# Attention scores of two heads issued as a pair from the two halves of the array's rows

## The chip, the cores and the metric

The kernel runs on one core of a Trainium2 chip. The metric is the device time of one execution in microseconds (us). The core has TensorE (PE in the rows; PEld is its weight load), VectorE (DVE), ScalarE (ACT), GpSimd (POOL) and SyncE (SP), which here only issues DMAs.

## The reference, cut to what matters

Two layers run over 32 sequences of 256 tokens with 128 features. The change touches only the second layer's attention, which has 16 heads of 8 features:

```python
qkv = x @ Wqkv_w.T + Wqkv_b                        # -> q, k, v of [32, 16, 256, 8]
scores = einsum('bhsd,bhtd->bhst', q, k) / sqrt(8)
scores = scores * exp(-abs(distance_decay) * dist)
out = einsum('bhst,bhtd->bhsd', softmax(scores), v)
x = x + (out @ out_w.T + out_b) + moe(x)           # x in moe and attention: the layer norm of x
```

`moe` is a mixture of 8 experts with a hidden size of 512, of which each token takes two; the kernel sorts the token rows by expert and works through them in tiles of 128 rows.

## The kernel before, in words

The first layer, the second layer norm and the routing take the first 565 us and are not touched. The last part (from line 1190 on) takes the 32 sequences one after the other, one batch each. A batch n is cut into 16 slots (`UNITS`), one for each head, and every engine has its program for a slot written out in `body`, in a fixed order. There are three kinds of batch: seven `FIRST` ones (attention alone, while GpSimd scatters the token rows by expert), 23 `MOE` ones (attention and six expert tiles each) and two `LAST_ONES` (attention, and the expert results added into `x`). The 23 are seen in the profile as 138 issues of the rows of an expert tile, six to a batch.

**Operands of the scores.** q and k are split into three bf16 parts each, so that the products of the six pairs of parts in `PAIRS` add up to nearly f32. The parts go to DRAM (line 1337) and come back (line 1345, `stack`) so that for each head the 6 x 8 = 48 rows that belong together lie on partitions 0 to 47 of `qst` and `kst`; the head is a block of 256 columns. `KZ = 96` rows are used in the multiplication, of which 48 to 95 are zeros. Each `stack` is 12 DMAs of 64 KB from SP's queue, issued a batch ahead.

**A head in slots.** In slot s TensorE issues two matmuls of 96 rows x 128 weight columns x 256 moving columns for head s (line 1519), into the PSUM bank `S_BANK[s % 2]`. VectorE multiplies them by the decay and takes row maxima (line 1757, two instructions and two reads of the maximum), writing `sc[s % 4]`. A subtraction of the maximum follows: on GpSimd in `MOE` batches (line 1814), on ScalarE and VectorE in the `FIRST` ones (lines 1589 and 1664), on GpSimd and ScalarE in the last. Two slots later TensorE transposes the head (`turn`, line 1481, four transposes), ScalarE takes the exponential (line 1583), and four heads at a time are multiplied with v (`values`, line 1489, 16 matmul instructions in 128x32 column tiles) in slots 2, 6, 10 and 14.

**Other work in the slots.** `SLOT_OPS` places small steps, which share one PSUM bank, `misc`, and so pass it on from one to the next by `misc_free`: v (slot 3), oT (slots 4, 8, 11, 15: transposes of the values, which VectorE then normalises, lines 1695 and 1697, in its next slot), aT (5), pr (7), nT (9), qk (12) and pv, the values. ScalarE evacuates nT, aT and pv (line 1563). `TILE_OPS` places the six expert tiles of a `MOE` batch: gu (gate and up, line 1459, 16 matmul instructions) in slots 0, 3, 5, 8, 10, 12, and yx (down product and the transposition of a later tile, lines 1466 and 1472, 9 instructions) in slots 4, 6, 9, 11, 13, 15. Between them ScalarE takes a tanh (line 1578), VectorE forms the hidden values (`hidden`, lines 1677 and 1679) and copies the results and the transposed rows (`yx_copy`, lines 1713 and 1714), and gu of a tile waits for such a copy and for the hidden values of the tile ahead of it.

**Order.** In a slot TensorE does: scores, turn of the head two back, the misc step, the expert step. VectorE does: what belongs to the misc step of the slot before, `yx_copy` of the slot before, the maxima of head s, `hidden` of a gu in the slot before, and then single steps (`rest_b` in slot 1, the copy `nin` in slot 4, the bias in slot 13, `rest_a` in slot 15). TensorE's wait ahead of the scores of head s is for the maxima of head s - 2, whose bank they take; VectorE's is for the scores of head s and for the turn of head s - 4, whose `sc` buffer it takes.

Of the kernel before, what the change touches and what calls it, by code (L numbers as in the profile page):

```python
# [4 lines left out]
F32 = mybir.dt.float32  # L5
# [7 lines left out]
P = 128  # L13
# [27 lines left out]
def build(nc, h, h_t, w_lr_t, att, wf_t, ln_gamma, ln_beta, w_gate_up, w_down, w_qkv_t, qk_bias, v_bias,  # L41
# [14 lines left out]
    with ctx:  # L56
# [1149 lines left out]
        PAIRS = [(0, 0), (0, 1), (0, 2), (1, 0), (1, 1), (2, 0)]  # L1206
        KZ = 96
        VW = 32
# [3 lines left out]
        def sbm(name, shape, dt=F32):  # L1212
            return ma.enter_context(nc.sbuf_tensor(name, shape, dt))
# [5 lines left out]
        qkp = sbm("qkp", [P, 3 * 2 * S], BF16)  # L1219
        qst = [sbm(f"qst{j}", [KZ, H1 * S], BF16) for j in range(2)]  # L1220
        kst = [sbm(f"kst{j}", [KZ, H1 * S], BF16) for j in range(2)]
        va = [sbm(f"va{j}", [P, 2 * H1 * VW]) for j in range(2)]
# [107 lines left out]
        with nc.Block() as block:  # L1330
            @block.sync
            def _(sp):
# [6 lines left out]
                def stack(k, j):  # L1339

                    sp.wait_ge(parts_out, (k + 1) * 16)
                    sp.sem_inc(sp_passed, 1)
                    for r, (a, b) in enumerate(PAIRS):
                        for s, dst, part in ((0, qst[j], a), (1, kst[j], b)):
                            sp.dma_start(dst[r * HD1:(r + 1) * HD1, :].rearrange("d (h n) -> d h n", n=S),
                                         parts_dram[j].rearrange("(h d) a s n -> a s d h n", d=HD1)[part, s])\
                              .then_inc(stacked, 16)

# [76 lines left out]
                for i in range(NW):  # L1425
                    sp.wait_ge(w_in[i], (MB * TPB // NW + 1) * 32)
                sp.wait_ge(stacked, NB * 16 * 2 * len(PAIRS))


            @block.tensor  # L1430
            def _(pe):
# [80 lines left out]
                def body(n, j, kind):  # L1512
                    tiles = kind == MOE
                    first = isinstance(n, int) and n == 0
                    pe.wait_ge(stacked, (n + 1) * 16 * 2 * len(PAIRS))
                    for s in range(UNITS):
                        pe.wait_ge(scored_max, n * UNITS + s - 1 + EARLY)
                        for i in range(QT):
                            mm = pe.matmul(S_BANK[s % 2][:, i * S:(i + 1) * S], qst[j][:, s * S + i * P:s * S + (i + 1) * P],  # L1519
                                           kst[j][:, s * S:(s + 1) * S], start=True, stop=True)  # L1520
                        mm.then_inc(scores, 1)
                        if s >= LAG or not first:
# [35 lines left out]
            def _(act):  # L1558
# [55 lines left out]
                for st in kst:  # L1614
                    act.activation(st[:, :].bitcast(F32), zero_tile[0:KZ, 0:1].broadcast_to((KZ, H1 * S // 2)),
                                   ACT.Copy).then_inc(stack_zeroed, 1)
# [15 lines left out]
            def _(dve):  # L1632
# [99 lines left out]
                def body(n, j, kind):  # L1732
                    tiles = kind == MOE
                    first = isinstance(n, int) and n == 0
                    for s in range(UNITS):
# [12 lines left out]
                        if tiles and (s or not (isinstance(n, int) and n == FREE)):  # L1748
                            for op, i in TILE_OPS.get((s - 1) % UNITS, []):
                                if op == "yx":  # L1750
                                    yx_copy(n if s else n - 1, i, j if s else 1 - j)
                        dve.wait_ge(scores, n * UNITS + s + 2)
                        dve.wait_ge(turned, n * UNITS + s - 3 + EARLY)
                        dve.sem_inc(dve_passed, 1)
                        for i in range(QT):
                            q = (s % 4) * QT + i
                            ins = dve.tensor_tensor_reduce(sc[s % 4][:, i * S:(i + 1) * S], S_BANK[s % 2][:, i * S:(i + 1) * S],  # L1757
                                                           decay[:, i * S:(i + 1) * S], 1.0, -3.0e38,
                                                           ALU.mult, ALU.max, rmx[:, q:q + 1])
                            ins.then_inc((max_first, scored_max)[i], 1)  # L1760
                        if kind == FIRST and s % 2:
# [164 lines left out]
```

## Time and profile before

| | |
|---|---|
| median of 3 runs | 1721.89 us (1721.54 to 1722.20) |
| the profiled execution | 1722.21 us, its span 1720.4 us |
| `FIRST` batches, from the first scores | 593.9 to 767.7 us, 7 batches |
| `MOE` batches | 767.7 to 1648.0 us, 23 batches |
| last two batches | 1648.0 to about 1711 us |
| TensorE busy over the span | 1402.4 us (82%) |
| VectorE, ScalarE, GpSimd busy | 1258.9, 730.4 and 879.5 us |

A time ahead of an operation is its start from the span's start. Matmuls are pipelined, so the duration of one (0.27 us) is longer than the distance to the next; what a group of them takes is read from its start to the start of the next group.

### The profile page before, as it was taken

How to read it: one execution, taken by the hardware profiler on the slowest of the kernel's cores; microseconds unless marked ns; L12 is line 12 of the kernel's file. 1: busy time of each engine (PE TensorE's matmuls, PEld its weight loads, DVE VectorE, ACT ScalarE, POOL GpSimd, SP SyncE). 2: the span in 40 equal slices, each digit the busy share in tenths (PEclk: the TensorE clock that was granted, in tenths of full speed). 3: DMA queues.
4: the chain of work that ended last, by engine and by line, in shares of the span. 5: the costliest groups of instructions: out<-in, count | busy, mean ns of one | idle time of the engine just before them, and what ended most of it. 6: DMA issues, size and time to landing. Idle time of an engine off the chain costs nothing.

```text
span 1720.4 us, 41466 instructions
## 1 busy us (share of the span) xinstructions
PE 1402.4 (82%) x10969; PEld 1129.6 (66%) x10970; DVE 1258.9 (73%) x4102; ACT 730.4 (42%) x1472; POOL 879.5 (51%) x1235
## 2 busy tenths in 40 slices
PE   8882666665664388889999999999999999999976
PEld 5671444443463255568888888888888888888854
DVE  5747999999847477777667777776776677767757
ACT  2212333333232288884444444444444444444445
POOL 0002666666610677635555555555555555555545
PEclk9777788878755599999999999999999999999988
DMA  6000000000030355465566655556666555555666
GB/s 216 1 1 0 1 0 0 0 0 0 1 83 0 79 98 99 96 119 142 130 133 140 141 131 128 134 137 130 132 132 147 125 137 128 136 137 127 138 160 215
DMA packets 145909, 165.85 MB, mean 96 GB/s; under 512 B 16304, under 2 KB 95984, under 8 KB 145680
## 3 DMA queue, kind: packets, MB, share of 16 engines
q1 hardware_dynamic: 137040, 146.72, 37.5%
q0 software_dynamic: 8768, 18.11, 3.8%
q14 instruction: 78, 0.64, 0.2%
q8 instruction: 23, 0.38, 0.1%
HBM read 128.83 MB, written 35.94 MB: 96 GB/s over the span
## 4 chain that ended last, share of the span: by engine, by line
PE 45%; DVE 9%; issue 6%; ACT 3%; DMA 2%; DVEq 1%; SPq 1%; POOL 0%; ACTq 0%; POOLq 0%
PE bank L1459 15%; PE bank L1481 8%; PE bank L1489 6%; PE bank L1466 5%; PE bank L1519 5%; DVE sc L1757 3%; PE bank L1438 2%; DVE hh L1677 2%; ACT sc L1589 1%; ACT pt L1583 1%; PE bank L1504 1%; PE bank L1442 1%; PE bank L1508 1%; DMA wdm<-moe_slot_rows 1%; DMA kst<-qk_parts 1%
## 5 line engine op out<-in xcount | busy, mean ns | idle before, releaser
L1814 POOL TENSOR_SCALAR sc<-sc,rmx 128x256 f32<-128x256 f32 x768 | 384.9, 512 | 409.3 <-DVE rmx L1757 407.0
L1757 DVE CUSTOM_DVE_ANT_0 sc<-bank,decay 128x256 f32<-128x256 f32 x1024 | 386.5, 419 | 263.5 <-PE bank L1519 261.2
L1583 ACT ACTIVATE pt<-bank 128x512 f32<-128x512 f32 x512 | 305.0, 596 | 251.0 <-PE bank L1481 240.7
L1481 PE MATMUL bank<-ident,sc 128*128 128x128 f32 x2048 | 317.0, 276 | 7.3 <-POOL sc L1814 5.2
L1459 PE MATMUL bank<-yx,wst 128*128 128x128 f32 x2208 | 276.1, 278 | 5.6 <-DVE yx L1714 5.6
L1459 PEld LDWEIGHTS bank<-yx,wst 128*128 128x128 f32 x2208 | 258.9, 192 | 24.0 <-DVE yx L1713 10.2
L1481 PEld LDWEIGHTS bank<-ident,sc 128*128 128x128 f32 x2048 | 242.7, 142 | 25.7 <-ACT pt L1583 7.6
L1519 PE MATMUL bank<-kst,qst 96*128 96x256 bf16 x1024 | 200.7, 278 | 26.4 <-DMA kst<-qk_parts 15.7
L867 PE MATMUL bank<-wgu,f_xqT 128*128 128x352 f32 x256 | 114.8, 607 | 85.9 <-DVE f_hq L686 84.9
L1578 ACT ACTIVATE hh<-bank 128x512 f32<-128x512 f32 x138 | 82.5, 598 | 235.3 <-PE bank L1459 235.3
L1466 PE MATMUL bank<-wdm,hh 128*128 x1104 | 150.5, 279 | 9.0 <-issue 9.0
L1829 POOL DMA_INDIRECT moe_slot_rows<-yx,xr x138 | 140.0, 1015 | 29.0 <-issue 25.8
L1466 PEld LDWEIGHTS bank<-wdm,hh 128*128 128x128 f32 x1104 | 133.9, 191 | 24.1 <-issue 24.1
L1489 PE MATMUL bank<-pt,va 128*32 128x256 f32 x2048 | 139.1, 389 | 9.0 <-ACT nT L1563 3.8
L1833 POOL DMA_INDIRECT moe_x_rows<-y,slot x128 | 124.4, 972 | 42.4 <-issue 42.1
L867 PEld LDWEIGHTS bank<-wgu,f_xqT 128*128 128x128 f32 x256 | 61.4, 252 | 123.0 <-issue 109.7
L1519 PEld LDWEIGHTS bank<-kst,qst 96*128 96x128 bf16 x1024 | 93.4, 100 | 72.7 <-DVE rmx L1757 25.2
L1589 ACT ACTIVATE sc<-sc,rmx 128x256 f32<-128x256 f32 x200 | 94.9, 503 | 43.7 <-DVE rmx L1757 43.1
L814 ACT ACTIVATE f_sg<-bank 128x704 f32<-128x704 f32 x32 | 24.3, 758 | 192.9 <-PE bank L867 192.9
L1679 DVE SCALAR_TENSOR_TENSOR hh<-hh,bank 128x512 f32<-128x512 f32 x138 | 94.8, 687 | 4.8
L639 POOL TENSOR_TENSOR f_x<-f_x 128x512 f32<-128x512 f32 x16 | 27.2, 1702 | 132.6 <-DVE f_x L634 132.6
L1677 DVE SCALAR_TENSOR_TENSOR hh<-hh,bank 128x512 f32<-128x512 f32 x138 | 94.2, 683 | 0.0
(272 smaller groups left out, 2185.8 us busy)
## 6 DMA issues: line engine op xcount, KB each, us to landing
wst<-in_w_gate_t_dram SPq DMA_DIRECT2D x141, 256.0 KB, 2.9
wst<-in_w_up_t_dram SPq DMA_DIRECT2D x141, 256.0 KB, 3.6
qk_parts<-qkp SPq DMA_DIRECT2D x32, 384.0 KB
qst<-qk_parts SPq DMA_DIRECT2D x192, 64.0 KB
kst<-qk_parts SPq DMA_DIRECT2D x192, 64.0 KB
xr<-moe_x_rows SPq DMA_DIRECT2D x144, 65.0 KB, 3.2
xT<-in_h_t_dram SPq DMA_DIRECT2D x8, 512.0 KB, 8.7
y<-moe_slot_rows SPq DMA_DIRECT2D x8, 512.0 KB, 16.9
```

What stands on the lines that cost most here:

```text
L867: mm = pe.matmul(bank[2 * g + k][:, 0:FI], xqT[j][:, k * P:(k + 1) * P], wgu[:, g * FI:(g + 1) * FI], start=True, stop=True)
L1459: mm = pe.matmul(b[:, c * P:(c + 1) * P], wst[i % NW][:, o:o + P], yx[(i - 2) % NY][:, D:2 * D], start=True, stop=True)
L1466: mm = pe.matmul(G_BANK[:, 0:D], hh[i % 2][:, c * P:(c + 1) * P], wdm[:, bass.ds(col + c * D, D)], start=(c == 0), stop=(c == HC - 1))
L1481: mm = pe.transpose(T_BANK[u % 2][:, c * S + i * P:c * S + (i + 1) * P], sc[u % 4][:, i * S + c * P:i * S + (c + 1) * P], ident[:, :])
L1489: mm = pe.matmul(misc[i * VW:(i + 1) * VW, 0:S], va[j][:, (c * H1 + g * HG + i) * VW:(c * H1 + g * HG + i + 1) * VW], pt[(g % 2) * HG + i] ...
L1519: mm = pe.matmul(S_BANK[s % 2][:, i * S:(i + 1) * S], qst[j][:, s * S + i * P:s * S + (i + 1) * P], kst[j][:, s * S:(s + 1) * S], start=Tr ...
L1583: act.activation(pt[u % (2 * HG)][:, :], T_BANK[u % 2][:, :], ACT.Exp, scale=-1.0).then_inc(exped, 1)
L1677: dve.scalar_tensor_tensor(hh[i % 2][:, :], hh[i % 2][:, :], 1.0, g_bank(i, j)[:, :], ALU.add, ALU.mult).then_inc(h_half, 1)
L1757: ins = dve.tensor_tensor_reduce(sc[s % 4][:, i * S:(i + 1) * S], S_BANK[s % 2][:, i * S:(i + 1) * S], decay[:, i * S:(i + 1) * S], 1.0, - ...
L1814: pool.tensor_scalar(sc[s % 4][:, i * S:(i + 1) * S], sc[s % 4][:, i * S:(i + 1) * S], -1.0, rmx[:, q:q + 1], ALU.mult, ALU.add).then_inc( ...
L1829: pool.indirect_dma_start(slot_rows[:, :], bass.IndirectOffsetOnAxis(ap=xr[j][i][:, D:D + 1].bitcast(U32), axis=0), yx[i % NY][:, 0:D], No ...
L1833: pool.indirect_dma_start(x_rows[:, :], bass.IndirectOffsetOnAxis(ap=slot[:, t:t + 1], axis=0), y[:, t * RW:(t + 1) * RW], None).then_inc( ...
```

## The change

The 48 rows of an even head now lie on partitions 0 to 47 and those of an odd head on 64 to 111, and `KZ` becomes 64: `qst` and `kst` are 128 partitions high and half as wide (8 blocks of 256 columns). In every even slot TensorE issues the four matmuls of heads s and s + 1, alternating between the two halves of the rows and the two banks; in odd slots it issues none. The wait ahead of them is now for the maxima of head s - 1. VectorE takes the maxima of heads s and s + 1 one behind the other in the even slot, and none in the odd one. `stack` issues 24 DMAs of 32 KB where it issued 12 of 64 KB, and the zeroing of `qst` and `kst` ahead of the first batch covers half as many columns.

```diff
--- before.py
+++ after.py
@@ -1204,7 +1204,8 @@
             return first + (list(BEFORE) if n == NB else [o for o in MISC_OPS if not unused(n, o)]).index(op)
 
         PAIRS = [(0, 0), (0, 1), (0, 2), (1, 0), (1, 1), (2, 0)]
-        KZ = 96
+        KZ = P // 2
+        assert len(PAIRS) * HD1 <= KZ
         VW = 32
 
         ma = ExitStack()
@@ -1217,8 +1218,8 @@
         nin = sbm("nin", [P, S])
         qk = sbm("qk", [P, 2 * S])
         qkp = sbm("qkp", [P, 3 * 2 * S], BF16)
-        qst = [sbm(f"qst{j}", [KZ, H1 * S], BF16) for j in range(2)]
-        kst = [sbm(f"kst{j}", [KZ, H1 * S], BF16) for j in range(2)]
+        qst = [sbm(f"qst{j}", [P, H1 // 2 * S], BF16) for j in range(2)]
+        kst = [sbm(f"kst{j}", [P, H1 // 2 * S], BF16) for j in range(2)]
         va = [sbm(f"va{j}", [P, 2 * H1 * VW]) for j in range(2)]
         sc = [sbm(f"sc{j}", [P, BANK]) for j in range(4)]
         pt = [sbm(f"pt{j}", [P, BANK]) for j in range(2 * HG)]
@@ -1342,9 +1343,10 @@
                     sp.sem_inc(sp_passed, 1)
                     for r, (a, b) in enumerate(PAIRS):
                         for s, dst, part in ((0, qst[j], a), (1, kst[j], b)):
-                            sp.dma_start(dst[r * HD1:(r + 1) * HD1, :].rearrange("d (h n) -> d h n", n=S),
-                                         parts_dram[j].rearrange("(h d) a s n -> a s d h n", d=HD1)[part, s])\
-                              .then_inc(stacked, 16)
+                            for k in range(2):
+                                sp.dma_start(dst[k * KZ + r * HD1:k * KZ + (r + 1) * HD1, :].rearrange("d (h n) -> d h n", n=S),
+                                             parts_dram[j].rearrange("(h k d) a s n -> a s k d h n", k=2, d=HD1)[part, s, k])\
+                                  .then_inc(stacked, 16)
 
                 def load_weights(k, t):
 
@@ -1424,7 +1426,7 @@
                         sp.wait_ge(x_in[(FREE + k) % 2][i], (MB + 2 - k) // 2 * 16)
                 for i in range(NW):
                     sp.wait_ge(w_in[i], (MB * TPB // NW + 1) * 32)
-                sp.wait_ge(stacked, NB * 16 * 2 * len(PAIRS))
+                sp.wait_ge(stacked, NB * 16 * 4 * len(PAIRS))
 
 
             @block.tensor
@@ -1512,13 +1514,17 @@
                 def body(n, j, kind):
                     tiles = kind == MOE
                     first = isinstance(n, int) and n == 0
-                    pe.wait_ge(stacked, (n + 1) * 16 * 2 * len(PAIRS))
+                    pe.wait_ge(stacked, (n + 1) * 16 * 4 * len(PAIRS))
                     for s in range(UNITS):
-                        pe.wait_ge(scored_max, n * UNITS + s - 1 + EARLY)
-                        for i in range(QT):
-                            mm = pe.matmul(S_BANK[s % 2][:, i * S:(i + 1) * S], qst[j][:, s * S + i * P:s * S + (i + 1) * P],
-                                           kst[j][:, s * S:(s + 1) * S], start=True, stop=True)
-                        mm.then_inc(scores, 1)
+                        if s % 2 == 0:
+                            pe.wait_ge(scored_max, n * UNITS + s + EARLY)
+                            for i in range(QT):
+                                for k in range(2):
+                                    at_k, o = slice(k * KZ, (k + 1) * KZ), s // 2 * S
+                                    mm = pe.matmul(S_BANK[k][:, i * S:(i + 1) * S], qst[j][at_k, o + i * P:o + (i + 1) * P],
+                                                   kst[j][at_k, o:o + S], start=True, stop=True)
+                                    if i == QT - 1:
+                                        mm.then_inc(scores, 1)
                         if s >= LAG or not first:
                             turn(n, s)
                         for op in SLOT_OPS.get(s, []):
@@ -1612,7 +1618,7 @@
                             split_a(n + 2)
 
                 for st in kst:
-                    act.activation(st[:, :].bitcast(F32), zero_tile[0:KZ, 0:1].broadcast_to((KZ, H1 * S // 2)),
+                    act.activation(st[:, :].bitcast(F32), zero_tile[:, 0:1].broadcast_to((P, H1 * S // 4)),
                                    ACT.Copy).then_inc(stack_zeroed, 1)
                 act.sem_inc(exped, EARLY)
                 act.sem_inc(subbed_low, EARLY)
@@ -1749,15 +1755,16 @@
                             for op, i in TILE_OPS.get((s - 1) % UNITS, []):
                                 if op == "yx":
                                     yx_copy(n if s else n - 1, i, j if s else 1 - j)
-                        dve.wait_ge(scores, n * UNITS + s + 2)
-                        dve.wait_ge(turned, n * UNITS + s - 3 + EARLY)
-                        dve.sem_inc(dve_passed, 1)
-                        for i in range(QT):
-                            q = (s % 4) * QT + i
-                            ins = dve.tensor_tensor_reduce(sc[s % 4][:, i * S:(i + 1) * S], S_BANK[s % 2][:, i * S:(i + 1) * S],
-                                                           decay[:, i * S:(i + 1) * S], 1.0, -3.0e38,
-                                                           ALU.mult, ALU.max, rmx[:, q:q + 1])
-                            ins.then_inc((max_first, scored_max)[i], 1)
+                        for u in (s, s + 1) if s % 2 == 0 else ():
+                            dve.wait_ge(scores, n * UNITS + u + 2)
+                            dve.wait_ge(turned, n * UNITS + u - 3 + EARLY)
+                            dve.sem_inc(dve_passed, 1)
+                            for i in range(QT):
+                                q = (u % 4) * QT + i
+                                ins = dve.tensor_tensor_reduce(sc[u % 4][:, i * S:(i + 1) * S], S_BANK[u % 2][:, i * S:(i + 1) * S],
+                                                               decay[:, i * S:(i + 1) * S], 1.0, -3.0e38,
+                                                               ALU.mult, ALU.max, rmx[:, q:q + 1])
+                                ins.then_inc((max_first, scored_max)[i], 1)
                         if kind == FIRST and s % 2:
                             subtract(n, s)
                         if tiles:
```

## Rows read from the trace of the kernel before

**Rows 1.** The page: busy time of the engines, and the group of the rows sent home.

```profile
PE 1402.4 (82%) x10969; PEld 1129.6 (66%) x10970; DVE 1258.9 (73%) x4102; ACT 730.4 (42%) x1472; POOL 879.5 (51%) x1235
...
L1829 POOL DMA_INDIRECT moe_slot_rows<-yx,xr x138 | 140.0, 1015 | 29.0 <-issue 25.8
```

**Rows 2.** Busy time by stretch: length, PE, PEld, DVE, ACT, POOL, clock, DMA.

```profile
640.00:660.00 20.00, 16.40 (x157) 11.24 (x150) 15.76 (x73) 17.99 (x42) 14.02 (x23) 1.00 0.49 93
...
1000.00:1040.00 40.00, 38.22 (x356) 32.24 (x354) 28.68 (x111) 17.46 (x32) 22.53 (x41) 1.00 0.60 134
```

**Rows 3.** Timeline of TensorE, scores of slots 0, 4, 8, 10, 12, 14, 0; columns: start, length, instruction.

```profile
996.66 0.38 PE L1519 MATMUL bank<-kst,qst 96*128 96x256 bf16 x2
...
1004.53 0.38 PE L1519 MATMUL bank<-kst,qst 96*128 96x256 bf16 x2
...
1014.38 0.38 PE L1519 MATMUL bank<-kst,qst 96*128 96x256 bf16 x2
...
1019.15 0.38 PE L1519 MATMUL bank<-kst,qst 96*128 96x256 bf16 x2
...
1024.67 0.39 PE L1519 MATMUL bank<-kst,qst 96*128 96x256 bf16 x2
...
1030.34 0.38 PE L1519 MATMUL bank<-kst,qst 96*128 96x256 bf16 x2
...
1034.62 0.38 PE L1519 MATMUL bank<-kst,qst 96*128 96x256 bf16 x2
```

**Rows 4.** The same timeline, slots 12 to 15.

```profile
1026.89 1.95 PE L1459 MATMUL bank<-yx,wst 128*128 128x128 f32 x16
1028.68 0.38 PE L1519 MATMUL bank<-kst,qst 96*128 96x256 bf16 x2
...
1030.56 0.60 PE L1481 MATMUL bank<-ident,sc 128*128 128x128 f32 x4
1031.09 1.07 PE L1489 MATMUL bank<-pt,va 128*32 128x256 f32 x16
1032.10 0.39 PE L1519 MATMUL bank<-kst,qst 96*128 96x256 bf16 x2
...
1032.76 0.38 PE L1504 MATMUL bank<-ident,ot 128*128 128x128 f32 x2
1033.52 1.15 PE L1466 MATMUL bank<-wdm,hh 128*128 x8 [0.37 <-issue]
```

**Rows 5.** Timeline of VectorE, slots 4 and 5.

```profile
1005.13 0.42 DVE L1757 CUSTOM_DVE_ANT_0 sc<-bank,decay 128x256 f32<-128x256 f32 x1 [0.94 <-PE bank L1519]
...
1005.82 0.68 DVE L1677 SCALAR_TENSOR_TENSOR hh<-hh,bank 128x512 f32<-128x512 f32 x1
```

**Rows 6.** Timeline of TensorE, slot 5: what it waits for.

```profile
1007.86 0.44 PE L1506 MATMUL bank<-ident,at 128*128 128x128 f32 x2 [0.63 <-DVE at L1697]
1008.55 2.02 PE L1459 MATMUL bank<-yx,wst 128*128 128x128 f32 x16 [0.26 <-DVE yx L1714]
```

**Rows 7.** Timeline of ScalarE, slot 11: the tanh of the gu in slot 10.

```profile
1022.99 0.60 ACT L1578 ACTIVATE hh<-bank 128x512 f32<-128x512 f32 x1 [1.57 <-PE bank L1459]
```

**Rows 8.** Timeline of VectorE, slots 11 and 12.

```profile
1024.09 0.68 DVE L1677 SCALAR_TENSOR_TENSOR hh<-hh,bank 128x512 f32<-128x512 f32 x1
...
1025.65 0.22 DVE L1697 TENSOR_TENSOR at<-bank,rz 128x64 f32<-128x64 f32 x1
```

**Rows 9.** Timeline of TensorE, slot 12.

```profile
1025.92 1.13 PE L1438 MATMUL bank<-nT,wqkv 128*128 128x256 f32 x4 [0.43 <-DVE at L1697]
```

**Rows 10.** The chain of waits ahead of the first batch; columns: start, length, what.

```profile
570.42 1.76 DVE qst L1790
...
583.30 10.54 DMA kst<-qk_parts
```

**Rows 11.** Timeline of SyncE's queue: the first and the last of a stack's 12 DMAs.

```profile
1006.58 0.33 SPq L1345 DMA_DIRECT2D qst<-qk_parts  x1
...
1011.63 1.03 SPq L1345 DMA_DIRECT2D kst<-qk_parts  x1
```

## The prediction

> **What bounds the kernel now.** I read the page first, for the shares of the engines [rows 1]: TensorE is busy 82% of the span, VectorE 73%. An average over unlike stages says little, so next the busy time by stretch [rows 2]: in a MOE batch TensorE is busy 38.22 of 40 us at a clock of 1.00 and VectorE 28.68; in a FIRST batch ScalarE is the fullest (17.99 of 20 us) and TensorE has 3.6 us in 20 free. 138 row issues, six to a batch, make 23 MOE batches [rows 1], so a microsecond in a MOE batch is 23 us in the kernel. Then the timelines of one such batch, engine by engine. From slot 0 to the next slot 0 it takes 1034.62 - 996.66 = 37.96 us [rows 3]. It is TensorE's own work but for a few places where it waits for VectorE: slot 5 (0.63 + 0.26 us) and slot 12 (0.43 us), and 0.37 us of issue in slot 15 [rows 4, 6, 9]. So two things decide: what the scores cost on the array, and when VectorE gets to the steps for which TensorE waits.
>
> **The array's time for a pair.** Now a head's two matmuls take 0.22 us (1030.34 to 1030.56) [rows 3, 4], a pair 0.44. After, the four alternate between halves of the rows. If the halves run side by side the four take as long as two: 0.22. That tiles do so on this chip the values show: 16 instructions of 256 columns take 1.01 us (1031.09 to 1032.10), where 16 of 128 columns on the full array take 1.79 [rows 4]; one after the other they would need 3.58.
>
> What going into another tile shape and back costs, I take from the same values, the nearest rows. In: the four transposes from 1030.56 take 0.44, to 1031.00, and the values start at 1031.09, so 0.09. Out: four side by side make four rounds of 2 x 0.112 = 0.90, and it takes 1.01, so 0.11. And the first transpose behind it cannot have its weights loaded early, which I put at 0.07 (an estimate, below the 0.112 that one f32 instruction takes in rows 4). Together 0.27. The bounds: below, no cost at all, since 96 and 128 rows mix freely now and rows are not columns; above, these 0.27 with the four matmuls one behind the other. A pair is then 0.22 at best, 0.22 + 0.27 = 0.49 in my case, and 0.44 + 0.27 = 0.71 at worst, against 0.44 now. I take 0.49: the rows have one kind of change of tile shape, and it costs on both sides.
>
> The Trainium skill (TensorEngine Tiling (Array Packing), Key Properties) says that changing the tiling mode, not just the tile, drains the array. The rows with the values agree (0.09 and 0.11 us), and by that rule the same toll is due eight times more in a batch, on rows as on columns.
>
> **The batch, two slots at a time.** Even slots get 0.49, odd slots nothing, where each had 0.22.
> - Slots 0 and 1: 0.49 - 0.44 = +0.05.
> - Slots 2 and 3: the pair +0.05, but v in slot 3 waits until ScalarE has evacuated the values. The like row is oT in slot 15, 0.66 after the end of the values (1032.10 to 1032.76) [rows 4]. In these 0.66 now lie 0.22 of scores and 0.44 of turn; the scores go, the 0.66 stay: +0.22. Some 0.08 of a small wait ahead of the values goes: +0.19.
> - Slots 4 and 5: here VectorE is late. From its first maximum (1005.13) to the hidden values it takes 0.69 [rows 5]; behind them come the hidden values, `nin`, the normalisation, for which aT waits, and `yx_copy`, for which gu waits [rows 6]. VectorE was waiting for the scores (0.94 us idle) and will be again, so nothing absorbs the second head's maxima: +0.69. The scores come 0.10 later for the way in. Slot 5 lost its scores, but they lay ahead of a wait. +0.79.
> - Slots 6 and 7: +0.05 (counted +0.04).
> - Slots 8 and 9: now 4.77 [rows 3]. The pieces without a wait are pair 0.49, turns 2 x 0.44, oT and nT 0.21 each, gu 1.79, yx 1.00 (slot 13 is 1.66 long, less 0.66) and make 4.58; oT no longer meets VectorE's addition late. -0.18.
> - Slots 10 and 11: +0.05.
> - Slots 12 and 13: VectorE gains. Now gu of slot 10 ends, its tanh starts at 1022.99, and the hidden values wait for the maxima of head 11 until 1024.09 [rows 7, 8]. Without maxima in slot 11 they start when the tanh ends, 1022.99 + 0.60 + 0.06 = 1023.65, 0.44 earlier, and the normalisation and qk (1025.92) [rows 9] with them. Counted on TensorE, where turn now ends at 1024.67 + 0.66 = 1025.33 and 0.59 is lost ahead of qk, about 0.10 stays lost: -0.49 + 0.05 = -0.43 (with the rounding).
> - Slots 14 and 15: the pair +0.05, and oT again stays 0.66 behind the values, with yx 0.76 behind oT [rows 4], where 0.22 of it was the scores: +0.27.
>
> The sum is 0.05 + 0.19 + 0.79 + 0.04 - 0.18 + 0.05 - 0.43 + 0.27 = +0.78 us a batch, 23 times +18.0. The wait for the maxima of head s - 1 is one for a thing long done (VectorE ends a pair's maxima 2 us into a slot pair of 3.1 us or more), so it costs nothing; if VectorE fell a slot back, it would hold the scores, turn and gu behind it. The turns find their subtraction done: GpSimd has 17 of 40 us free [rows 2].
>
> **FIRST and last batches.** ScalarE bounds the first seven and the array's extra 0.05 a pair is hidden in TensorE's free time. The late normalisation of slot 5 is there too, and the early one of slot 12. I take a third of the MOE figure, +0.3 each, +2 in all (bounds -0.5 and +0.8 a batch, from the two terms of VectorE); for the last two +0.5.
>
> **The stack.** 24 DMAs instead of 12 on SP's queue: issuing 12 takes 6.1 us now (1006.58 to 1012.66), the first 0.33 and the last, held back, 1.03 us [rows 11]; it takes up to twice as long after. Weights and rows of later tiles are queued behind them and go up to 6 us later; those weights are for tiles of slot 12, 14 us on, so they are covered, and the stack itself has over 20 us before its batch begins. Ahead of the first batch it is not covered: the last DMA lands 10.54 us after its issue [rows 10]. The bytes are the same and the transfer, not the issue, sets the end, so I take 0, bounds -1 and +4 (12 issues more at the 0.33 of the first). The zeroing of `qst` is twice 1.76 us long on the chain [rows 10]; halved, with ScalarE's halved too, the next step there, the first qk sum, is late 1.1 less: -1.1.
>
> **Sum.** The profiled execution took 1722.2 (span 1720.4, 1.8 around it), 0.3 over the median. 1722.2 + 18.0 + 2 + 0.5 - 1.1 = 1741.6; less 0.3, 1741.
>
> **Rivals.**
> 1. The change of tile shape is free for rows. A pair is 0.24 (0.22, and 0.02 for its own weights). The 0.25 less comes off slots 0, 6, 8, 10 and 14 in full (1.25), 0.10 in slot 4, nothing in slots 2 and 12, where TensorE then waits for ScalarE and VectorE: 0.78 - 1.35 = -0.57 a batch, -13, with the first stage 0 instead of +2: 1708, faster. It ends on the other side, and the point is a toll of 0.14 us: above it slower, below it faster. For it speaks that 96 and 128 rows follow one another without a gap; against it, the toll of the values. The Trainium skill (TensorE: Matmul & The Clock Gate, Part 3) has a pack of row tiles take one matmul and some 4 ns for each further tile; by that alone this is the result.
> 2. The halves don't overlap (the weight loads of the two or their streams get in each other's way). A pair is 0.71: +0.22 in six slots and half of that in slots 4 and 12, +1.55 a batch more than forecast, 23 x 2.33 = 54, with 3 for the rest: 1778. The overlap of the values speaks against it, in which the tiles are columns.
> 3. No toll and no overlap, the change of the code's order alone: a pair 0.44, +0.78 - 7 x 0.05 = +0.43, 23 x 0.43 = +10 and 1 for the rest: 1733. The change would then not do what it says.
> 4. VectorE's 0.69 of slot 4 is absorbed (for instance since it starts earlier than I think): forecast less 23 x 0.69 = 16, 1725.
>
> **How the numbers follow.** Forecast 0.42, rival 1 0.30, rival 2 0.10, rival 3 0.07, rival 4 0.11. A measurement of this kernel tells 0.2% (3.4 us) from no change. Slower: the forecast, rivals 2 and 3 and the upper part of rival 4 (0.03), 0.62; the same: the rest of rival 4, 0.08; faster: rival 1, 0.30. The range goes from a few us below rival 1's 1708, 1703, up to 1765, where the overlap is half lost or the toll doubled; rival 2 and a little beyond either end are left out. The forecast's own range is 1731 to 1752.
>
> **What would show it.** In the timeline of TensorE: turn starts 0.45 to 0.5 after the pair (right), 0.25 (rival 1), 0.7 (rival 2). In slot 5, aT and gu some 0.8 us later after the scores of slot 4 than now, idle for VectorE's normalisation and copy; in slot 12 the wait ahead of qk almost gone; in slots 3 and 15 a gap behind turn. DMAs of the stack issue in 24 rows, and TensorE never waits for a stack but the first. I am wrong if the batch of MOE is shorter than 37.96 us.

## The result and the profile after

The changed kernel takes 1745.4 us (median of 4 runs, 1738.0 to 1749.9) against 1722.05 us before: the ratio is 1.0115, 95% interval 1.0059 to 1.0171. It is slower by about 1.2%; 1741 us was forecast. The profiled execution is the fastest of the four, 1738.0 us with a span of 1736.0 us, so its parts add up to +15.6 us over the span of before, not to the +23 of the medians.

The page after, groups of the scores and the DMA queue (before, the scores are `96x256`, 200.7 us busy, and queue 1 takes 37.5% of the 16 engines):

```profile
L1524 PE MATMUL bank<-kst,qst 64*128 64x256 bf16 x1024 | 101.9, 278 | 34.9 <-DVE rmx L1764 22.9
...
q1 hardware_dynamic: 140112, 146.73, 28.0%
```

The busy time of the 1024 score matmuls has halved: the union of their spans, since they overlap. The second line is one that I had not expected: the same bytes take a quarter less of the DMA engines' time.

The timeline of TensorE over one MOE batch of the changed kernel, the pairs of scores and the first turn behind one (start, length, instruction), to be laid beside [rows 3]:

```profile
997.14 0.39 PE L1524 MATMUL bank<-kst,qst 64*128 64x256 bf16 x4
997.47 0.66 PE L1483 MATMUL bank<-ident,sc 128*128 128x128 f32 x4
997.96 1.95 PE L1461 MATMUL bank<-yx,wst 128*128 128x128 f32 x16
...
1000.28 0.39 PE L1524 MATMUL bank<-kst,qst 64*128 64x256 bf16 x4
...
1005.19 0.39 PE L1524 MATMUL bank<-kst,qst 64*128 64x256 bf16 x4
...
1009.22 0.44 PE L1508 MATMUL bank<-ident,at 128*128 128x128 f32 x2 [1.39 <-DVE at L1703]
1009.92 2.02 PE L1461 MATMUL bank<-yx,wst 128*128 128x128 f32 x16 [0.26 <-DVE yx L1720]
1011.87 0.39 PE L1524 MATMUL bank<-kst,qst 64*128 64x256 bf16 x4
...
1015.87 0.39 PE L1524 MATMUL bank<-kst,qst 64*128 64x256 bf16 x4
...
1020.52 0.39 PE L1524 MATMUL bank<-kst,qst 64*128 64x256 bf16 x4
...
1026.07 0.39 PE L1524 MATMUL bank<-kst,qst 64*128 64x256 bf16 x4
...
1031.27 0.39 PE L1524 MATMUL bank<-kst,qst 64*128 64x256 bf16 x4
...
1035.80 0.39 PE L1524 MATMUL bank<-kst,qst 64*128 64x256 bf16 x4
...
1039.48 0.39 PE L1524 MATMUL bank<-kst,qst 64*128 64x256 bf16 x4 [0.47 <-DVE rmx L1764]
```

A pair takes 0.33 us from its start to the turn (997.14 to 997.47) and the turn 0.49 where it took 0.44 [rows 4: 1030.56 stands 0.22 behind its scores]. Slot 5 shows the largest loss: 1.39 us idle ahead of aT for 0.63 [rows 6]. Slot 12 has no wait ahead of qk any more [rows 9: 0.43]. VectorE in slot 4 of the same batch, the first maximum and the hidden values, 1.38 us apart where it was 0.69 [rows 5]:

```profile
1005.80 0.42 DVE L1764 CUSTOM_DVE_ANT_0 sc<-bank,decay 128x256 f32<-128x256 f32 x1 [1.44 <-PE bank L1524]
...
1007.18 0.68 DVE L1683 SCALAR_TENSOR_TENSOR hh<-hh,bank 128x512 f32<-128x512 f32 x1
```

Where the span's 15.6 us arise, measured between the same instructions in both traces (aT, the transposes of a batch's attention, comes in slot 5 of the batch behind it, so the first one lies in the second batch):

| stretch | before | after | difference |
|---|---|---|---|
| start to the first aT | 626.50 | 620.33 | -6.2 |
| from there to aT in the first MOE batch | 152.47 | 152.81 | +0.3 |
| from there 22 batches, to aT in the last MOE batch | 842.23 | 868.35 | +26.1 |
| from there to the end | 99.19 | 94.55 | -4.6 |

The 22 batches are not alike. Seventeen take 39.12 us on average, 0.84 over the 38.28 of before; five take 40.6 to 40.8. The busy time by stretch shows what those five have (stretch, length, PE, PEld, DVE, ACT, POOL, clock, DMA); 1284 to 1288 is the gu of slot 5 in one of them:

```profile
1283.00:1284.00 1.00, 0.44 (x2) 0.20 (x2) 0.65 (x4) 0.17 (x1) 0.00 (x0) 1.00 0.45 132
1284.00:1285.00 1.00, 0.59 (x3) 0.62 (x4) 0.16 (x1) 0.21 (x1) 0.00 (x0) 0.73 0.52 142
1285.00:1286.00 1.00, 1.00 (x7) 1.00 (x6) 0.00 (x0) 0.00 (x0) 0.00 (x0) 0.50 0.43 94
1286.00:1287.00 1.00, 1.00 (x6) 1.00 (x6) 0.00 (x0) 0.00 (x0) 0.00 (x0) 0.50 0.31 83
1287.00:1288.00 1.00, 1.00 (x8) 0.84 (x6) 0.00 (x0) 0.00 (x0) 0.00 (x0) 0.57 0.35 95
1288.00:1289.00 1.00, 1.00 (x13) 0.62 (x16) 0.39 (x3) 0.60 (x1) 0.00 (x0) 1.00 0.36 90
```

And the timeline of TensorE at the same place:

```profile
1283.35 0.44 PE L1508 MATMUL bank<-ident,at 128*128 128x128 f32 x2 [1.39 <-DVE at L1703]
1284.41 3.65 PE L1461 MATMUL bank<-yx,wst 128*128 128x128 f32 x16 [0.62 <-DVE yx L1720]
```

The granted clock goes from 1.00 (2.4 GHz) to 0.50 (1.2 GHz) just behind the 1.39 us of idle, the short aT and the next wait, and comes back some 3 us later; gu takes 3.65 us for 2.02. This is worth (40.68 - 39.12) = 1.56 us each time, 7.8 us in the 22 batches. The last MOE batch has a sixth such fall, at 1642.9, which the table has in its last row. In the trace of before no MOE batch has one. Why it is these batches and not their neighbours, which have the same idle, is not shown. How the rest of the +23 us of the medians divides is not shown either: the other three executions (1743.5 to 1749.9 us, clock 0.892 to 0.897, against 0.900) were not traced and may have more such falls, but longer executions of other kernels here that were traced (experiments 2 and 11, clock 0.892 and 0.895) reach a like instruction of the first layer (line 634) at 159.3 and 161.2 us for 150.6 before, ahead of all that the change touches.

The Trainium skill (TensorE: Matmul & The Clock Gate, Part 1) tells that this clock has two levels and falls when the array is idle. The rows agree as to the levels (1.00 and 0.50) and the order of events.

### The profile page after: what moved, and what is told of

Its sections match the earlier page's. It is cut to its first block, busy times and chain, and to the rows that moved or that the text cites. A ratio compares the mean times of both kernels' runs of the same rounds, so it can differ in the third digit from the quotient of the medians.

```text
span 1736.0 us, 41626 instructions
## 1 busy us (share of the span) xinstructions
PE 1405.4 (81%) x10969; PEld 1066.6 (61%) x10970; DVE 1257.4 (72%) x4102; ACT 715.6 (41%) x1472; POOL 871.8 (50%) x1235
## 4 chain that ended last, share of the span: by engine, by line
PE 45%; DVE 10%; issue 6%; ACT 3%; SPq 1%; DMA 1%; DVEq 1%; ACTq 0%
PE bank L1461 14%; PE bank L1483 10%; PE bank L1468 5%; PE bank L1491 5%; DVE sc L1764 4%; PE bank L1524 4%; PE bank L1440 2%; PE bank L1506 1%; DVE hh L1683 1%; PE bank L1444 1%; ACT sc L1595 1%; PE bank L1510 1%; SPq L1347 1%; DVE rmx L1764 1%; PE bank L1474 1%
## 5 line engine op out<-in xcount | busy, mean ns | idle before, releaser
L1821 POOL TENSOR_SCALAR sc<-sc,rmx 128x256 f32<-128x256 f32 x768 | 376.7, 504 | 433.8 <-DVE rmx L1764 431.5
L1764 DVE CUSTOM_DVE_ANT_0 sc<-bank,decay 128x256 f32<-128x256 f32 x1024 | 372.0, 419 | 135.6 <-PE bank L1524 132.9
L1483 PE MATMUL bank<-ident,sc 128*128 128x128 f32 x2048 | 327.0, 283 | 0.5 <-POOL sc L1821 0.5
L1461 PE MATMUL bank<-yx,wst 128*128 128x128 f32 x2208 | 281.3, 282 | 9.8 <-DVE yx L1720 9.8
L1461 PEld LDWEIGHTS bank<-yx,wst 128*128 128x128 f32 x2208 | 266.2, 196 | 25.5 <-DVE yx L1719 14.6
L1483 PEld LDWEIGHTS bank<-ident,sc 128*128 128x128 f32 x2048 | 225.4, 142 | 91.1 <-issue 50.6
L1836 POOL DMA_INDIRECT moe_slot_rows<-yx,xr x138 | 140.1, 1015 | 26.9 <-issue 22.0
L1524 PE MATMUL bank<-kst,qst 64*128 64x256 bf16 x1024 | 101.9, 278 | 34.9 <-DVE rmx L1764 22.9
L1764 DVE DVE_READ_ACCUMULATOR2_ANT rmx<- 128x1 f32 x1024 | 84.0, 82 | 0.0
```

The lines of the kernel that those rows point to most:

```text
L1461: mm = pe.matmul(b[:, c * P:(c + 1) * P], wst[i % NW][:, o:o + P], yx[(i - 2) % NY][:, D:2 * D], start=True, stop=True)
L1483: mm = pe.transpose(T_BANK[u % 2][:, c * S + i * P:c * S + (i + 1) * P], sc[u % 4][:, i * S + c * P:i * S + (c + 1) * P], ident[:, :])
L1524: mm = pe.matmul(S_BANK[k][:, i * S:(i + 1) * S], qst[j][at_k, o + i * P:o + (i + 1) * P], kst[j][at_k, o:o + S], start=True, stop=True)
L1764: ins = dve.tensor_tensor_reduce(sc[u % 4][:, i * S:(i + 1) * S], S_BANK[u % 2][:, i * S:(i + 1) * S], decay[:, i * S:(i + 1) * S], 1.0, - ...
L1821: pool.tensor_scalar(sc[s % 4][:, i * S:(i + 1) * S], sc[s % 4][:, i * S:(i + 1) * S], -1.0, rmx[:, q:q + 1], ALU.mult, ALU.add).then_inc( ...
L1836: pool.indirect_dma_start(slot_rows[:, :], bass.IndirectOffsetOnAxis(ap=xr[j][i][:, D:D + 1].bitcast(U32), axis=0), yx[i % NY][:, 0:D], No ...
```

## The experiments

Theory: the loss is (a) VectorE's second maxima in slot 4, ahead of the normalisation, with the clock falls that this idle brings, (b) cover lost in slots 3 and 15, and (c) a toll of some 0.25 us for each change of tile shape, of which the overlap of the halves pays 0.22. Against it, 11 us are given back at the two ends by a stack that lands earlier. The rivals are that the toll alone costs, that the halves don't overlap, and for the ends that the DMAs' size, their pattern or their partitions count.

**1. Both tolls and no overlap: one head a slot, on halves.** The order of before, the operands of the change.

```diff
-                        if s % 2 == 0:
-                            pe.wait_ge(scored_max, n * UNITS + s + EARLY)
+                        pe.wait_ge(scored_max, n * UNITS + s - 1 + EARLY)
+                        k, o = s % 2, s // 2 * S
...
-                        for u in (s, s + 1) if s % 2 == 0 else ():
+                        for u in (s,):
```

> Operands as in the changed kernel, but one head a slot, scores and maxima, as in the kernel before, so that the change of tile shape is paid 16 times a batch and nothing overlaps. Theory (0.09 in, 0.11 out and 0.05 for the first transpose, each time): 0.25 us more a head, 4.0 us a batch less what slots 5, 12 and 15 hide (0.6 to 0.9), 23 times 3.2, less 11 at the ends: about 1785 us (1770 to 1800). Rival (the toll is owed to the pair, not to the shape): 1712 us.

Measured: 1773.6 us (two runs, 1768.3 and 1779.0), ratio 1.029 (1.0237 to 1.0344); a MOE batch is 40.50 us, 2.2 over before, where I expected 3.2, so of the 4.0 us of toll 1.8 don't show: waits shrink by 0.9 (ahead of aT 0.24 for 0.63, of qk none for 0.43, in slot 15 0.26 for 0.37), and behind the values the scores add no way in (1.01 us from the values to them, as before); the rest stays open. The timeline of its TensorE:

```profile
1014.25 0.39 PE L1523 MATMUL bank<-kst,qst 64*128 64x256 bf16 x2
1014.57 0.66 PE L1483 MATMUL bank<-ident,sc 128*128 128x128 f32 x4
1015.15 1.07 PE L1491 MATMUL bank<-pt,va 128*32 128x256 f32 x16
1016.16 0.39 PE L1523 MATMUL bank<-kst,qst 64*128 64x256 bf16 x2
```

Two matmuls of one head take 0.32 us to the turn; the four of a pair take 0.33. That is the overlap, shown: the second head costs 0.01 us. It shows the toll too: 0.32 where 96 rows take 0.22. The rival that the halves don't overlap falls.

**2. The order of the change without halves.** The kernel before, 96 rows and 12 DMAs, but both heads' matmuls in the even slot and the maxima in pairs.

```diff
+                        if s % 2 == 0:
+                            pe.wait_ge(scored_max, n * UNITS + s + EARLY)
+                            for u in (s, s + 1):
...
+                        for u in (s, s + 1) if s % 2 == 0 else ():
```

> The kernel before with the order of the change alone: operands stay 96 rows high and 12 DMAs, but the four matmuls of two heads are issued in the even slot and the maxima are taken in pairs. Theory (most of the loss is the order: late normalisation in slot 5 and lost cover in slots 3 and 15): a MOE batch of about 38.9 us on average for 38.3 before and 39.15 after, no gain at either end, 1736 us (1732 to 1748, the upper part if the clock falls in slot 5 as it did in five batches of the changed kernel). Rival (the loss is the toll of the array tiles): 1722 us.

Measured: 1740.7 us, ratio 1.0096 (1.0067 to 1.0126), with five clock falls (40.3 to 40.4 us); the other 17 batches take 38.90 us on average. So order alone costs 0.62 of the 0.84 us a batch and brings the falls; shape tolls less overlap cost the other 0.22, or 0.03 us a pair. The rival falls. The idle ahead of aT is there without any halves:

```profile
1020.52 0.44 PE L1506 MATMUL bank<-ident,at 128*128 128x128 f32 x2 [1.33 <-DVE at L1699]
```

**3. Maxima back at one head a slot.** The changed kernel with one edit.

```diff
-                        for u in (s, s + 1) if s % 2 == 0 else ():
+                        for u in (s,):
```

> The changed kernel with VectorE's maxima back at one head a slot; the scores are still issued in pairs from two halves. Theory (0.69 us a batch is the second head's maxima ahead of the hidden values in slot 4, and the long idle there lets the clock fall): the idle ahead of aT in slot 5 goes from 1.39 back to about 0.7 us, the clock stays at 1.00, a MOE batch is 38.5 to 38.8 us with a new wait of 0.3 us ahead of the scores of slot 8, 1718 to 1724 us. Rival (the toll on the array is what costs): 1740 us as the changed kernel.

Measured: 1726.4 us, ratio 1.0020 (1.0004 to 1.0036). The timeline of its TensorE:

```profile
1010.44 0.44 PE L1508 MATMUL bank<-ident,at 128*128 128x128 f32 x2 [0.70 <-DVE at L1703]
1011.13 2.02 PE L1461 MATMUL bank<-yx,wst 128*128 128x128 f32 x16 [0.25 <-DVE yx L1720]
...
1017.59 0.39 PE L1524 MATMUL bank<-kst,qst 64*128 64x256 bf16 x4 [0.44 <-DVE rmx L1764]
```

The idle is 0.70 again, no MOE batch has a clock fall, and the batch is 38.69 us. The wait of slot 8 is there, 0.44. The sum missed what it does to the FIRST batches: 25.65 us each for 24.9 in the changed kernel, with 17.2 us of waits of the scores for the maxima of the head ahead over that stage. Scores in pairs want maxima in pairs there. The time is above the 1718 to 1724 us that I gave.

**4. The second maxima behind the hidden values** (slots 4 and 6 of MOE batches).

```diff
+                            maxima(s)
+                            if not late:
+                                maxima(s + 1)
...
                                 if op == "gu":
                                     hidden(n, i, j)
+                        if late:
+                            maxima(s + 1)
```

> The changed kernel with one edit: in slots 4 and 6 of MOE batches VectorE takes the maxima of the second head behind the hidden values instead of ahead of them. Theory: idle ahead of aT shorter by 0.69 us, unless the copy and normalisation then wait for the maxima all the same, in which case nothing is gained in slot 5 (the second maxima still stand ahead of them) and only the down product of slot 6 profits; so between 1717 us (if the wait was for the hidden values) and 1740 us (if VectorE's sum of work ahead of the normalisation is what counts).

Measured: 1746.4 us, ratio 1.0140 (1.0111 to 1.0169). The idle ahead of aT stays at 1.39 and six batches have a clock fall. It is VectorE's sum of work ahead of the normalisation that counts, not which of its pieces comes first: from the first maximum to the normalisation it takes 3.14 us (1005.86 to 1009.00) as in the changed kernel (1005.80 to 1008.94). That is what I said for this case, but the time lies above the 1740 us that I gave for it. Its VectorE:

```profile
1006.55 0.68 DVE L1683 SCALAR_TENSOR_TENSOR hh<-hh,bank 128x512 f32<-128x512 f32 x1
...
1007.88 0.42 DVE L1764 CUSTOM_DVE_ANT_0 sc<-bank,decay 128x256 f32<-128x256 f32 x1
...
1009.00 0.22 DVE L1703 TENSOR_TENSOR at<-bank,rz 128x64 f32<-128x64 f32 x1
```

**5. Head 5's maxima in slot 5**, behind the normalisation and the copy; all others in pairs.

```diff
-                        for u in (s, s + 1) if s % 2 == 0 else ():
+                        for u in ((5,) if tiles and s == 5 else (4,) if tiles and s == 4 else (s, s + 1) if s % 2 == 0 else ()):
```

> The changed kernel with one edit: in MOE batches the maxima of head 5 are taken in slot 5, behind the normalisation and the copy, instead of in slot 4; all other maxima stay in pairs. Theory: idle ahead of aT falls by 0.69 to 0.7 us, the clock does not fall in slot 5 any more, a MOE batch is 38.4 to 38.6 us on average, the ends keep their gain: 1714 us (1709 to 1720). Rival (the clock falls for another reason, or the wait only moves to slot 6): 1730 us or more.

Measured: 1710.6 us, ratio 0.9934 (0.9916 to 0.9951): faster than before. Its TensorE in slot 5:

```profile
1001.80 0.44 PE L1508 MATMUL bank<-ident,at 128*128 128x128 f32 x2 [0.70 <-DVE at L1703]
1002.50 2.02 PE L1461 MATMUL bank<-yx,wst 128*128 128x128 f32 x16 [0.26 <-DVE yx L1720]
```

A MOE batch is 38.33 us, 0.79 less than the 39.12 of the changed kernel, and no batch has a clock fall. The maxima of one head, moved by one slot, are worth the whole of the MOE loss but for 0.05 us. This doesn't mean that the rest costs nothing: the toll is still paid (experiment 12 takes 0.35 us a batch off), and so is the cover lost in slots 3 and 15, which no run varied alone (+0.14 and +0.25 in the table of the next section); the earlier normalisation in slot 12 (-0.47 there) pays for them. The experiment also ties the falls to this idle: with 1.39 us of it they occur in two to six of 22 batches (experiments 4 and 6 and the changed kernel), with 1.33 (experiment 2) in five, with 0.70 or less in none (one traced execution of each kernel).

**6. The matmuls of one half first, then those of the other.**

```diff
-                            for i in range(QT):
-                                for k in range(2):
+                            for k in range(2):
+                                for i in range(QT):
```

> The changed kernel with the four matmuls of a pair in another order: both of the even head's half, then both of the odd head's, instead of alternating. If the halves overlap only when neighbours in the stream lie in different halves, one boundary is left where they do, and a pair takes about 0.33 us instead of 0.22 to the toll, a MOE batch 0.7 to 0.9 us longer: about 1755 us in one run. Rival (the overlap does not depend on the order): 1738 to 1748 us.

Measured: 1736.4 us in one run; a batch without a fall is 39.20 us for 39.12 in the changed kernel, and two of the 22 have a fall for five. The pair still takes 0.33 us to the turn:

```profile
1007.92 0.40 PE L1524 MATMUL bank<-kst,qst 64*128 64x256 bf16 x4
1008.25 0.66 PE L1483 MATMUL bank<-ident,sc 128*128 128x128 f32 x4
```

Two of the four start within 0.01 us and the other two 0.12 us later, as with alternation. The overlap does not need alternation in the stream; I had expected 0.11 us more.

**7 to 9, 11. Why the stack lands earlier.** All four are the kernel before with other destinations or splits of its stack, of which the core is shown, shortened. First the DMAs alone, 24 by heads (7); then 12, but the groups 16 partitions apart (8); then 24 by even and odd heads, as the change reads them, to the lower partitions (9); and 12 in turn below and above partition 64 (11).

```diff
 7: +  for k in range(2): dst[r * HD1:(r + 1) * HD1, k * 8 * S:(k + 1) * 8 * S]
 8: +  dst[r * 2 * HD1:r * 2 * HD1 + HD1, :]
 9: +  for k in range(2): dst[r * HD1:(r + 1) * HD1, :]  heads 2h + k
11: +  to = r % 2 * 64 + r // 2 * HD1;  dst[to:to + HD1, :]
```

> The kernel before with one thing of the change: each DMA of a stack is split in two of 8 heads, 24 of 32 KB for 12 of 64 KB, on the same 48 partitions. Theory (it is the size or number of the DMAs that made the stack land earlier): the wait for the first stack falls from 15.7 us to about 11.6 and the last two batches get some 5 us shorter, so about 1712 us (1709 to 1716). Rival (it is the spread over two partition halves): no change, 1722 us. Second rival (issue on SP's queue delays later weights): above 1722 us.

> The kernel before, its 12 DMAs a stack as they were, but the six groups of 8 rows of an operand lie 16 partitions apart, on 0 to 87, instead of 8 apart on 0 to 47; the matmul takes the same 96 rows. The question is why the stack of the changed kernel lands earlier, since splitting the DMAs by heads did nothing. Theory A (what counts is on how many partitions, or how widely, a stack is spread): first wait well below 15.7 us, last part shorter, about 1715 us. Theory B (it takes the upper half of the partitions, or the pattern of even and odd heads in DRAM): no change, 1722 us.

> The kernel before with its stack in 24 DMAs split into even and odd heads, the pattern in DRAM of the changed kernel, all to the same lower 48 partitions. Theory (the faster landing is due to the destination in both partition halves): no change, 1722 us, first wait about 15 us or more. Rival (it is the pattern read in DRAM): first wait 11.6 us, 1712 us.

> The kernel before with its 12 DMAs a stack of 64 KB and its 96 rows, but the six groups of 8 rows lie in turn below and above partition 64 (0, 64, 8, 72, 16, 80). All kernels whose stack goes evenly to both halves took 10.7 to 10.9 us from its first issue to the first scores; those with the lower half alone, or four groups below and two above, took 14.8 to 16.6. Theory (an even, alternating load on the two halves is what counts, whatever the number of DMAs): 11 to 12 us, and about 1713 us. Rival (it needs 24 smaller DMAs as well): 14 to 16 us, 1722 us.

Measured, in this order: ratios 1.0009 (0.9987 to 1.0030), 1.0026 (1.0008 to 1.0044), 1.0008 (0.9986 to 1.0030) and 1.0011 (0.9986 to 1.0035). None gained. From the first issue of the stack to the first scores it took 16.6, 15.4, 16.5 and 16.0 us, before 14.8, in the changed kernel 10.7.

**10. Both halves and full rows, in the order of before.** `kst` as in the change; `qst` 128 rows high with zeros where the other head's rows are, so that a score matmul takes 128 rows and no tile shape changes.

```diff
-        qst = [sbm(f"qst{j}", [KZ, H1 * S], BF16) for j in range(2)]
-        kst = [sbm(f"kst{j}", [KZ, H1 * S], BF16) for j in range(2)]
+        qst = [sbm(f"qst{j}", [P, H1 * S], BF16) for j in range(2)]
+        kst = [sbm(f"kst{j}", [P, H1 // 2 * S], BF16) for j in range(2)]
...
-                                           kst[j][:, s * S:(s + 1) * S], start=True, stop=True)
+                                           kst[j][:, s // 2 * S:(s // 2 + 1) * S], start=True, stop=True)
```

> Order of the kernel before, one head a slot, but kst as in the changed kernel (odd heads from partition 64 on) and qst 128 rows high with zeros in the half of the other head, so that every score matmul takes the whole 128 rows and no tile shape changes; 24 DMAs. Theory (the earlier stack comes from the two halves, the loss from order and toll): the MOE batch stays 38.3 us as before and both ends gain as in the changed kernel, 1712 us (1708 to 1716). Rival (the stack landed early because of something else in the changed kernel, such as TensorE's fewer reads): 1722 us.

Measured: 1712.6 us, ratio 0.9951 (0.9929 to 0.9973). A MOE batch is 38.26 us, as before; the whole gain is at the ends. The first scores of three kernels with their waits, first the one before:

```profile
593.88 1.03 PE L1519 MATMUL bank<-kst,qst 96*128 96x256 bf16 x4 [15.68 <-DMA kst<-qk_parts]
```

then the changed one:

```profile
589.10 0.60 PE L1524 MATMUL bank<-kst,qst 64*128 64x256 bf16 x4 [11.61 <-DMA kst<-qk_parts]
```

and experiment 10:

```profile
591.43 1.03 PE L1521 MATMUL bank<-kst,qst 128*128 128x256 bf16 x4 [11.71 <-DMA kst<-qk_parts]
```

The other end is in the chain of waits: the first slot rows of the last batches are issued on SP's queue right behind a stack (its last DMA at 1659.36) and came 11.54 us after their issue before,

```profile
1661.03 11.54 DMA wdm<-moe_slot_rows
```

and 3.73 us in experiment 10:

```profile
1659.90 3.73 DMA wdm<-moe_slot_rows
```

What counts in the spread is narrowed, not settled. Neither the size of the DMAs, nor the pattern read, nor an even load on both halves is enough by itself. All kernels that gain (the changed one and 1, 3, 4, 5, 6, 10, 12) write a stack to 96 partitions, 4 KB of each operand to one; all that don't write 8 KB to each of 48. The share of queue 1 sorts them alike: 26.9 to 28.4% against 35.3 to 39.2%. But the number of partitions was not varied alone: all that gain also have 24 DMAs to both halves, and no run has 12 DMAs on 96 partitions.

**12. The best parts together.** Both halves, 128 rows, scores in pairs, maxima as in experiment 5.

```diff
+                            for u in (s, s + 1):
+                                    mm = pe.matmul(S_BANK[u % 2][:, i * S:(i + 1) * S], qst[j][:, u * S + i * P:u * S + (i + 1) * P],
+                                                   kst[j][:, s // 2 * S:(s // 2 + 1) * S], start=True, stop=True)
```

> The best parts together: operands in both partition halves and 24 DMAs, but every score matmul on the full 128 rows (qst with zeros in the other head's half), scores issued in pairs, maxima in pairs except head 5's in slot 5 of MOE batches. Against the changed kernel with that order (1710.6 us) only the toll of the array tiles goes. Theory (a pair with its toll costs 0.49 against 0.44 without): 0.2 to 0.36 us less a batch, 1702 to 1706 us. Rival (the toll is hidden behind other waits by now): 1710 us.

Measured: 1706.2 us, ratio 0.9889 (0.9852 to 0.9926), the fastest here; a MOE batch is 37.98 us. Against experiment 5 that is 0.35 us less a batch, the toll less the overlap, at the upper end of what was expected. Here a pair takes 0.44 us to the turn, the overlap gone, and the turn 0.53 to the values, as before the change:

```profile
1010.65 0.60 PE L1523 MATMUL bank<-kst,qst 128*128 128x256 bf16 x4
1011.09 0.60 PE L1483 MATMUL bank<-ident,sc 128*128 128x128 f32 x4
1011.62 1.07 PE L1491 MATMUL bank<-pt,va 128*32 128x256 f32 x16
```

The two intervals overlap by 0.001, so the batch lengths say this more clearly than the times.

## Why the prediction was right or wrong

The forecast was 1741 us, 18 of its 19 us in the MOE batches; measured were 1745.4. The traced execution is +15.6 us, of which +26.1 in the MOE batches and -10.8 at the two ends. Step by step, with the batch of the timeline shown above, two slots at a time from slot 0:

| slots | forecast | measured |
|---|---|---|
| 0, 1 | +0.05 | +0.04 |
| 2, 3 | +0.19 | +0.14 |
| 4, 5 | +0.79 | +0.80 |
| 6, 7 | +0.04 | +0.03 |
| 8, 9 | -0.18 | -0.12 |
| 10, 11 | +0.05 | +0.03 |
| 12, 13 | -0.43 | -0.47 |
| 14, 15 | +0.27 | +0.25 |
| batch | +0.78 | +0.70 |

- **The toll.** 0.49 for a pair was 0.47: about 0.09 in (996.94 and 0.11 to 997.14), 0.33 to the turn, 0.05 on the turn. The values' column tiles were the right rows to take it from, and the Trainium skill's rule that a mode change drains the array (TensorEngine Tiling (Array Packing), Key Properties) agrees with the rows: 64-row tiles pay too, 0.32 us for a head where 96 rows take 0.22. Rivals 1 and 3, free shape changes or no overlap, fell in experiment 1. The order alone, which rival 3 priced at 0.43 us a batch, costs 0.62 (experiment 2), without the falls.
- **Overlap.** Shown by experiment 1 against the changed kernel. Rival 2 fell.
- **VectorE in slot 4.** Right to 0.01 us, and experiment 5 removes it. Rival 4 fell.
- **The wait for head s - 1 costs nothing: wrong in every second batch.** VectorE has an idle at the loop's turn that waits for nothing in the profile, 2.1 us before and 2.3 after; then its pair of maxima ends late and the scores of slot 2 wait (1039.48, 0.47 us idle for `rmx`). I read one batch and took it for all 23. With the mean over the batches without a clock fall, +0.84, the sum came out nearly right all the same.
- **The clock: missing.** I had the clock at 1.00 from the stretch of before and kept it, though I lengthened an idle there from 0.63 to 1.3 us. It cost 7.8 us in the 22 batches of the traced execution, and one more fall in the last row.
- **The stack: wrong.** I took the landing at 0 since the bytes are the same; it is 4.0 us earlier at the start and earlier ahead of the last batches. Forecast -1.1 at the start and +0.5 at the end, measured -6.2 and -4.6. The bound -1 was too near. The zeroing gave 0.8 of the forecast 1.1 (the first sum of q and k starts at 571.34 for 572.11, where it now waits 1.18 us for TensorE), the landing 4.0; the other 1.4 of the 6.2 lie in the first batch and were not traced further.
- **FIRST batches.** +2 forecast, +0.3 measured.

So the closeness of the total is partly luck: the missed 10 us at the ends and the missed 8 us or more of clock have opposite signs. And 1741 is near the median alone: the traced execution is +15.6 us for the +19.4 of the sum.

## What to carry to other kernels

Pair work by what it does to the engine that serves the next step: two heads' maxima in one slot cost TensorE nothing directly, but 0.8 us a batch and falls of the clock through a normalisation queued behind them. A row-tiled pair that overlaps fully can still gain nothing if each visit to the tile shape is as short as the toll for it; zeros in the unused rows gave the same data layout without it. And when an idle next to heavy matmuls grows, price the clock as well as the idle.

## What the runs showed of the hardware

- Two 64-row matmul pairs in different halves take as long as one (0.33 against 0.32 us to the next instruction), in either order in the stream.
- A change of array tile shape costs about 0.25 us for 64-row tiles (0.09 in, 0.11 out, 0.05 on the first transpose behind); for the column tiles of the values it was 0.09 in and 0.11 out.
- The clock went to its lower level after an idle of 1.3 to 1.4 us and a second short wait in two to six of 22 like batches of an execution, and never after 0.7 us or less; a gu then took 3.65 us for 2.02.
- A stack of equal bytes took 10.5 to 10.9 us from its first issue to the first scores on 96 partitions and 14.8 to 16.6 on 48, and DMA queue 1's share fell from 37.5% to 28.0%; the number of partitions was not varied alone.
